# Set-up of an attention block: head 1's key rows move from ScalarE's DMA queue to SyncE's

### What is the reference?

```python
x = x + _L0_xattn_ref(_layernorm(x, axis=-1), ctx_512, Wq, Wkv, Wo)
x = x + _L0_attn_ref(_layernorm(x, axis=-1), ...)
x = x + _L0_ffn_ref(_layernorm(x, axis=-1), ...)

# _L0_xattn_ref(x, z, Wq, Wkv, Wo)
Q = (x @ Wq.T).reshape(B, xN, NUM_HEADS, HEAD_DIM)
KV = (z @ Wkv.T).reshape(B, zN, 2, NUM_HEADS, HEAD_DIM)
K = KV[:, :, 0]
V = KV[:, :, 1]
attn = jnp.einsum('bqhd,bkhd->bhqk', Q, K) * SCALE
attn = jax.nn.softmax(attn, axis=-1)
O = jnp.einsum('bhqk,bkhd->bqhd', attn, V).reshape(B, xN, DIM)
return O @ Wo.T
```

### Which lines change?

ScalarE issues no loads any more. The six key loads of head 1, and the six query loads that SyncE issued for it, are both made by SyncE in `load_head(1)`, which issues key and query loads in turn, as for every later head. ScalarE's wait for the last key part ahead of its copies goes with them.

```diff
             load_piece(1, s_first[1], LOWER_ROWS)
             load_piece(2, s_slot[0], HI_ROWS)
             load_piece(2, s_slot[0], LOWER_ROWS)
-            for i in range(len(PARTS_Q)):
-                sp.dma_start(qp[i * DH:(i + 1) * DH, 1, :], qpart[DH:2 * DH, PARTS_Q[i], 0, :]).then_inc(s_slot[1], 16)
-            for h in range(2, RING - 1):
+            for h in range(1, RING - 1):
                 load_head(h)
...
             for use in BANKS_FIRST:
                 work(SETUP, use)
-                if use in (("V", 3), ("V", 4), ("V", 5)):
-                    if use == ("V", 3):
-                        act.wait_ge(s_klo, NC)
-                    for i in range(2 * use[1] - 6, 2 * use[1] - 4):
-                        nc.scalar.dma_start(kp[i * DH:(i + 1) * DH, 1, :], kpart[DH:2 * DH, PARTS_K[i], 0, :]).then_inc(s_slot[1], 16)
                 if use[0] == "K" and use[1]:
                     work(SETUP, ("K_mid", use[1] - 1))
```

### What did one profiled run look like?

One profiled execution on the slowest core, in us unless ns is written; L12 is line 12 of the kernel. 1 busy time (PEld: TensorE's weight loads), 2 busy tenths in 40 slices (PEclk: granted clock), 3 DMA queues, 4 the chain that ended last, 5 costly groups with the idle time before them and its releaser, 6 DMA issues.

```text
span 1270.3 us, 23680 instructions
## 1 busy us (share of the span) xinstructions
PE 1089.4 (86%) x8772; PEld 579.0 (46%) x8772; DVE 1032.6 (81%) x1905; ACT 918.3 (72%) x1922; POOL 575.0 (45%) x305
## 2 busy tenths in 40 slices
PE   6799999999989989999988999899989888872654
PEld 4355555555444445455444445455444434441221
DVE  5688987776889997886889997886889998626985
ACT  4487777876879987786879987786888886735422
POOL 5121046711069998111069998111069993001630
PEclk9899999999999999999999999999999999876996
DMA  6668665555356555444446554444446563011210
GB/s 154 94 102 169 129 104 88 99 89 115 63 87 135 126 111 115 82 97 89 78 86 131 125 115 102 83 95 83 78 77 121 90 97 50 1 60 22 72 41 8
DMA packets 67667, 116.36 MB, mean 92 GB/s; under 512 B 18144, under 2 KB 44640, under 8 KB 60992
## 3 DMA queue, kind: packets, MB, share of 16 engines
q1 hardware_dynamic: 67360, 114.06, 47.3%
q10 hardware_dynamic: 192, 0.79, 0.6%
HBM read 60.12 MB, written 1.18 MB: 48 GB/s over the span
## 4 chain that ended last, share of the span: by engine, by line
PE 63%; DVE 17%; ACT 8%; issue 6%; POOL 4%; DMA 2%; SPq 1%; DVEq 0%; POOLq 0%
PE ps_o L767 17%; PE ps_s L754 15%; PE ps_m L742 13%; DVE mx L1277 5%; PE misc L789 4%; PE misc L805 3%; ACT prob L971 2%; PE misc L852 2%; PE misc L819 2%; DVE wbuf L1480 2%; DVE hs L1480 2%; DVE xc L1459 1%; PE misc L874 1%; POOL xc L1237 1%; ACT misc L1101 1%
## 5 line engine op out<-in xcount | busy, mean ns | idle before, releaser
L1277 DVE TENSOR_REDUCE mx<-ps_m 128x1 f32<-128x512 f32 x1024 | 655.0, 683 | 137.9 <-PE ps_m L742 134.2
L971 ACT ACTIVATE prob<-ps_s 128x512 f32<-128x512 f32 x1024 | 564.7, 598 | 200.3 <-PE ps_s L754 195.1
L754 PE MATMUL ps_s<-qp,kp 98*128 98x256 bf16 x2048 | 402.6, 279 | 23.9 <-ACT prob L971 22.7
L742 PE MATMUL ps_m<-kp,qp 96*128 96x512 bf16 x1024 | 387.5, 387 | 17.7 <-DVE mx L1277 13.8
L754 PEld LDWEIGHTS ps_s<-qp,kp 98*128 98x128 bf16 x2048 | 170.9, 99 | 280.2 <-ACT prob L971 159.5
L767 PE MATMUL ps_o<-prob,v_all 128*17 128x256 f32 x4096 | 282.4, 395 | 0.7 <-ACT prob L971 0.7
L1194 POOL TENSOR_TENSOR krest<-krest,kpart 128x512 f32<-128x512 f32 x28 | 32.7, 1169 | 271.4 <-ACT kpart L992 271.4
L1201 POOL TENSOR_TENSOR kpart<-krest,kpart 128x512 bf16<-128x512 f32 x55 | 63.8, 1161 | 196.2 <-ACT kpart L1011 196.2
L767 PEld LDWEIGHTS ps_o<-prob,v_all 128*17 128x17 f32 x4096 | 95.9, 98 | 112.0 <-issue 59.5
L742 PEld LDWEIGHTS ps_m<-kp,qp 96*128 96x128 bf16 x1024 | 101.7, 99 | 71.7 <-DVE mx L1277 39.8
L1159 POOL TENSOR_TENSOR xbuf<-u_s,bc 128x1024 f32<-128x1024 f32 x32 | 77.9, 2434 | 122.0 <-DVE u_s L1451 104.2
(11 more groups left out here) (222 smaller groups left out, 1184.8 us busy)
## 6 DMA issues: line engine op xcount, KB each, us to landing
kp<-kpart SPq DMA_DIRECT2D x372, 128.0 KB, 3.3
ctx_c<-in_ctxT SPq DMA_DIRECT2D x109, 256.0 KB, 3.2
bc<-bc_scratch SPq DMA_DIRECT2D x128, 128.0 KB, 3.7
qp<-qpart SPq DMA_DIRECT2D x384, 8.0 KB, 3.2
wbuf<-in_winT SPq DMA_DIRECT2D x4, 1024.0 KB, 7.8
x_next<-in_x SPq DMA_DIRECT2D x8, 256.0 KB, 4.0
wbuf<-in_woutT SPq DMA_DIRECT2D x3, 512.0 KB, 4.4
wbuf<-in_wgT SPq DMA_DIRECT2D x2, 512.0 KB, 5.0
```

The costliest lines, as they stand in the source:

```text
L742: mm(ps_m[:, U % 3, :], qp[0:SROWS, slot, t * P:(t + 1) * P], kp[0:SROWS, slot, c * 512:(c + 1) * 512], start=True, stop=True).then_inc(s_ ...
L754: last = mm(ps_s[:, i % 2, j * NQ:(j + 1) * NQ], kp[0:MROWS, slot, k * P:(k + 1) * P], qp[0:MROWS, slot, :], start=True, stop=True)
L971: f(prob[:, T % 3, half * 512:(half + 1) * 512], ps_s[:, i % 2, :], ACT.Exp).then_inc(s_exp, 1)
L1277: v.tensor_reduce(mx[:, head % 2, t, c:c + 1], ps_m[:, U % 3, :], AX_X, ALU.max).then_inc(s_red, 1)
```

### How long did it take before?

| | before |
|---|---|
| time, median of 3 runs | 1274.34 us (1271.49 to 1284.15) |
| time of the profiled execution | 1272.12 us |
| its span | 1270.3 us |
| PE busy | 1089.4 us (86%) |
| DVE busy | 1032.6 us (81%) |
| ACT busy | 918.3 us (72%) |
| POOL busy | 575.0 us (45%) |
| DMA queue q1 | 114.06 MB, 47.3% of 16 engines' span |
| DMA queue q10 | 0.79 MB, 0.6% of 16 engines' span |

### What was expected?

It took the set-up to be bound by loads, through the last load of head 0's third piece; VectorE's idle 3.03 us plus perhaps 1 us sum to minus 4 us, with the steady loop unchanged: 1270.5 us, from 1265 to 1276.5 us.

### Faster or slower?

About level: a run takes 0.37% less time than it did.

| | before | changed |
|---|---|---|
| median time | 1277.40 us (19 runs, 1271.49 to 1284.15) | 1271.38 us (19 runs, 1265.47 to 1278.86) |
| ratio | 1 | 0.9963, 95% interval 0.9945 to 0.998 |
| profiled execution: time, span | 1272.12, 1270.3 us | 1272.88, 1271.1 us |
| queue q10 (ScalarE's loads) | 0.79 MB | gone |

The change saves 0.37% of 1277.40 us, that is 4.7 us (2.6 to 7.0 us by the interval). The two medians alone lie 6.0 us apart; this text goes by the ratio, which comes with an interval. The gain is clear over 19 runs.

The account below looks back on a forecast made before the run.

Parts of the forecast that it names:

- the load lands late because ScalarE's loads are in flight: Set-up: head 0's third piece's last load takes 5.77 us, landing late while ScalarE's six 128 KB head 1 loads in flight.
- the load would then land in about 2.1 us: Set-up, head 0's third piece: its last load lands in about 2.1 us instead of 5.77, taking some 3.7 us off chain.
- VectorE's pace caps the gain at 3.03 us, plus about 1 us: Set-up: VectorE, busy until 32.69 us, sets the pace, so its idle 3.03 us are the likely gain, perhaps 1 us more.
- the extra 1 us: Set-up: perhaps 1 us more gain, from reductions that no longer wait.
- head 1's rows would be just in time: Set-up: SyncE's twelve loads take 7.2 us, last landing at 41.3 us; head 1's first unit runs at about 41.5 to 42.5.
- The other side: Set-up: SyncE issues twelve loads at 1.05 us each, last lands at 46.7 us, head 1 starts late, time about 1276 us.

### Why was the prediction right?

The main cause: before, the last 48 KB load of head 0's key rows, for which TensorE stood idle for 3.50 us, shared the DMA engines with ScalarE's six 128 KB loads of head 1; the change puts these 768 KB behind it on one queue. The DMA engines were busy for 0.92 of the time up to its landing, and for 0.51 after the change; of SyncE's nine 48 KB loads the five issued ahead of ScalarE's first landed in 2.1 us each, the four behind it in 3.4 to 5.8 us. With six extra 128 KB loads put back on ScalarE's queue, and nothing else of the kernel before but its wait ahead of them, TensorE reached the first unit that needs this load 9.04 us behind its first unit, against 9.03 us before and 6.18 us after the change; with six extra loads of 8 KB in their place it was 6.32 us.

The forecast was 4 us less, in the set-up alone: 1270.5 us from 1274.34. Measured were 1271.38 us against 1277.40 (medians of 19 runs, 6.0 us apart), with a ratio of 0.9963 (0.9945 to 0.998), by which it is 4.7 us; in the traces the stretch from head 0's first unit of scores (pass 1, for the maxima) to the start of pass 2 (the scores again, for exp) fell from 16.44 to 12.13 us, by 4.31 us. The median of the kernel before is itself only good to some 3 us (1274.34 us in 3 runs, 1277.40 in these 19, 1274.64 in 29 further ones), which moves the predicted time and not the predicted difference.

**That the load lands late because ScalarE's loads are in flight** was right. With ScalarE's loads kept on its own queue but held back until this load had landed, it landed in 3.60 us and the kernel took 0.9975 (0.9951 to 0.9998) of the time before; so a second queue by itself does not delay it.

**That the load would then land in about 2.1 us, as the median 48 KB load does**, was the term that was mis-sized: it takes 3.79 us in the changed kernel, 3.60 us with ScalarE's loads held back and 3.87 us with the 8 KB extras. In the run with ScalarE's loads held back SyncE issued only 8 KB query loads behind it, so the 128 KB loads that now follow it are not the reason for the longer time. The median of nine to twelve loads was simply not the time of the last. The packets of the DMA trace point to what held it: in all three runs fifteen of its sixteen packets of 3 KB had started by 31.46, 29.49 and 31.93 us, and the sixteenth started only at 32.50, 30.38 and 32.90 us, about 1 us ahead of the landing. That is when a 16 KB packet of another queue, q8, whose kind the trace calls "instruction", came to its end: at 32.51, 30.40 and 32.84 us. In the DMA view of the changed kernel from 31.50 to 31.60 us, in which it starts, it is

```profile
q8 instruction: 1, 0.02, 58.3%
```

That the one packet waited for the other is read from these times alone; no run takes the q8 packet away. The saving on this load is 5.77 - 3.79 = 1.98 us, not 3.7.

**That VectorE's pace caps the gain at 3.03 us, plus about 1 us** came out as 3.03 + 1.27 us, the two gaps between its reductions that are gone. So the mis-sized landing cost little: TensorE still waits 0.64 us for the load, but the reduction of that unit has to wait for earlier reductions in any case, and VectorE's sixteen reductions of head 0 run without a gap. That the extra 1 us came out near 1.27 us was partly luck, since the forecast gave no cause for it. What the forecast didn't name is how the 4.31 us come about: the last load is issued 0.88 us sooner (2.34 us behind the first unit instead of 3.22), because SyncE's issues no longer slow down beside 128 KB loads of a second queue (nine issues took 7.44 us, and now 5.64); it lands 1.98 us sooner; and some 1.46 us more are won behind it (5.95 us from there to pass 2, against 7.41), where TensorE, no longer idle for 3.50 us, stays at its higher clock: the eight matmuls of the last fill of values take 0.89 us in the chain of waits, and took 1.71 us.

**That head 1's rows would be just in time** was right: twelve loads were issued from 30.44 to 38.62 us (7.2 us forecast, 8.2 measured), the last of them, issued at 38.03 us, landed 3.6 us later, about 0.9 us ahead of head 1's first unit (42.54 us), which starts 2.94 us behind pass 2, as before, with no wait for a load.

**The other side, that SyncE keeps the slow pace of 1.05 us an issue**, didn't come: twelve issues in 8.18 us are 0.68 us each. The slow pace came in part from ScalarE's bytes, which the change takes away: with its loads held back SyncE's six query loads took 5.05 us against 6.30 before, and 1.67 us of the 5.05 were one issue, with nothing of ScalarE in flight. With the 128 KB extras put back the twelve issues took 11.3 us (30.65 to 41.95), the last landed at 44.80 us, and head 1's first unit began at 44.85 us, set by it; that kernel measured 1.0022 (0.9995 to 1.005).

The Trainium skill, "DMA: Bandwidth & Descriptors", section "Issuing engines are not separate DMA queues", says that loads started by different engines run on the same 16 DMA engines and interleave, and that issuing from several engines at once only saves issue time. The runs agree on the bytes: put back on ScalarE's queue, 768 KB delayed the first unit on the awaited load by 9.04 - 6.18 = 2.86 us, and 48 KB by 6.32 - 6.18 = 0.14 us.

### What carries over to other kernels?

When a second engine issues loads early, its bytes are served beside those that the critical engine waits for: here 768 KB held the awaited unit back by 2.86 us. Before loads are spread over queues, see which load ends the next wait, and let nothing large be in flight beside it that is needed only later; one queue in order of need did that here. Don't price the load that ends a burst at the median of its size; take that load's own line in the chain of waits.

### What did the runs show of the hardware?

Issuing slows with bytes in flight from another queue. SyncE's nine issues of the pieces took 5.64 us alone, 5.72 us beside six 8 KB loads from ScalarE, and 7.44 and 7.41 us beside six of 128 KB, single issues going from 0.59 us to between 0.93 and 1.39 us. It also holds for the other engine: ScalarE's six loads of 128 KB, issued in a row while SyncE issued head 1's query loads and head 2's loads, took 6.13 us, and the engine did no copies meanwhile.

Bytes of another queue are not the only thing beside which an issue slows. A single issue of SyncE took 1.18 us from 31.70 us in the changed kernel, 1.67 us from 29.09 us with ScalarE's loads held back, and 1.71 us from 31.51 us with the 8 KB extras. Each time the 16 KB "instruction" packet of queue q8 was in transfer (31.58 to 32.51, 29.10 to 30.40 and 31.28 to 32.84 us). Whether it is the cause stays open.

The same idle time did not bring the same clock. Behind 3.50 us of idle TensorE the granted clock was 0.54 over the next 3.5 us in one execution; behind 3.51 us, in the kernel with six extra 128 KB loads on ScalarE's queue, it was 0.84 over the next 1.65 us and 0.50 from there on. The fill of values in this stretch took 1.35 us there and 1.91 us in the kernel before; these 0.56 us are the larger part of the 0.85 us by which its stretch to pass 2 was shorter (15.59 against 16.44 us).
